# Four-layer graph network: 42 target nodes per pair of tiles in the message layer, edge runs in halves, edge features in two transfers

## What was changed

Message layer. `QW = 42` target nodes are taken for each pair of tiles, from 10 nodes further on for each pair, so that three parts of 42 nodes fill 126 partitions, and one matmul takes the place of three. The transposed one-hot is no longer made from the other one-hot: relative targets are stored as int16 rows in DRAM in the block ahead, a transfer spreads the rows of a group over 126 partitions, and VectorE compares. The sums use one-hots of 42 columns (72 for the first tile). The number of passes is computed anew (`qcnt`).

```diff
+    QW, QSTEP = P // 3, 10
+    QK, QLAST = 3 * QW, QSTEP * (U // 2 - 1)
+    QWIDE = QLAST + QW
 ...
-                        at = eng.value_load(basek_i[0:1, g:g + 1], min_val=0, max_val=NP)
+                        eng.wait_ge(q["ohTs"], k * NG + g + 1)
+                        eng.dma_start(rel_row[g % 2], rel_dram[g * U:(g + 1) * U, :].rearrange("(a u) e -> a (u e)", a=1).to_broadcast([QK, GE])).then_inc(q_rel[g % 2], 16)
+                        at = eng.value_load(qk_i[0:1, g:g + 1], min_val=0, max_val=NP + QW)
                         eng.wait_ge(q["pre"], k * NG + g + 1)
-                        eng.dma_start(qwin[g % 2][:, :], qtable[bass.ds(at, P), :]).then_inc(q_win[g % 2], 16)
+                        for h in range(U // 2):
+                            eng.dma_start(qwin[g % 2][0:QK, h, :], qtable[bass.ds(at + QSTEP * h, QW), :].rearrange("n (t f) -> (n t) f", f=F)).then_inc(q_win[g % 2], 16)
 ...
-                        nc.scalar.activation(flat(ohb[s % 2]), flat(oh32[s]), ACT.Copy).then_inc(q["ohb"], 1)
 ...
-                            last = nc.vector.tensor_scalar(oh32[s][:, u, :], iotak[:, :], dstrel[:, g, u:u + 1],
-                                                           None, ALU.is_equal)
+                            wide = QW if u else QWIDE
+                            last = nc.vector.tensor_scalar(oh32[s][:, u, 0:wide], iota_x[:, 0:wide],
+                                                           rel_own[:, g * U + u:g * U + u + 1], None, ALU.is_equal)
 ...
-                        nc.vector.tensor_copy(flat(ohT_sb), flat(ohT_ps)).then_inc(q["ohTs"], 1)
+                        nc.vector.tensor_scalar(flat(ohT[r]), rel_row[r], k_col[0:QK, :], None, ALU.is_equal).then_inc(q["ohTs"], 1)
 ...
-                        for u in range(U):
-                            last = nc.tensor.transpose(ohT_ps[:, u, :], ohb[r][:, u, :], identb[:, :])
 ...
-                            for part in range(3):
-                                last = nc.tensor.matmul(ps23[:, u, 0:F], ohT_sb[:, u, :], qwin[r][:, part * F:(part + 1) * F],
-                                                        start=False, stop=part == 2)
+                            last = nc.tensor.matmul(ps23[:, u, 0:F], ohT[r][:, u, :], qwin[r][0:QK, u // 2, :], start=False, stop=True)
 ...
-                            nc.tensor.matmul(ps[0:F, 0:P], h32[r][:, u * F:(u + 1) * F], oh32[s][:, u, :], start=(u == 0), stop=(u == U - 1))
+                            first_node, wide = QSTEP * (u // 2), QW if u else QWIDE
+                            nc.tensor.matmul(ps[0:F, first_node:first_node + wide], h32[r][:, u * F:(u + 1) * F], oh32[s][:, u, 0:wide], start=(u == 0), stop=(u == U - 1))
```

The block ahead of it gets a chain of 24 steps on VectorE, before its first chunk, with transposes on TensorE between them (cut here):

```diff
+                eng.wait_ge(t_link, 2)
+                for c in range(FULL + 1):
+                    wide = P if c < FULL else REST
+                    last = nc.tensor.transpose(ps67[0:wide, c, :], flat(dstrel[:, :, :])[:, c * P:c * P + wide], ident[:, :])
+                last.then_inc(t_pe, 1)
+                eng.wait_ge(t_link, 5)
+                nc.tensor.transpose(ps45[0:1, CB, :], t_max, ident[:, :])
+                nc.tensor.transpose(ps23[0:1, CB, :], t_min, ident[:, :]).then_inc(t_pe, 1)
+                eng.wait_ge(t_link, 16)
+                nc.tensor.matmul(ps67[:, CB, 0:1], ones_row[0:1, :], low_off, start=True, stop=True).then_inc(t_pe, 1)
 ...
+                tlink = Chain(eng, t_link, 0, 24)
+                tlink(nc.vector.tensor_tensor(dstrel[:, :, :], dstrel[:, :, :], u_step.unsqueeze(1).to_broadcast([P, NG, U]), ALU.subtract))
+                tlink(nc.vector.tensor_reduce(t_max, rel_far, AX.X, ALU.max))
+                tlink(nc.vector.tensor_reduce(t_min, flat(dstrel[:, :, :]), AX.X, ALU.min))
+                eng.wait_ge(t_pe, 1)
+                tlink(nc.vector.tensor_scalar(rel_rows[:, 0:FULL * P], flat(ps67[:, 0:FULL, :]), BIG, None, ALU.min))
 ...
+                eng.wait_ge(t_pe, 3)
+                tlink(nc.vector.tensor_copy(off_t, ps67[:, CB, 0:1]))
```

```diff
-                fetch_runs(step["tile"])
-                eng.wait_ge(s_fetch, 16 * NV)
-                fetch_runs(step["start"])
+                for h in range(2):
+                    fetch_runs(h, step["tile"])
+                for h in range(2):
+                    eng.wait_ge(s_fetch[h], 16 * HV)
+                    fetch_runs(h, step["start", h])
```

```diff
-                eng.dma_start(ea6.rearrange("p g c -> p (g c)"), ea6_dram[:, :]).then_inc(s_back, 16)
+                eng.dma_start(ea_flat[:, 0:FIRST_EA], ea6_dram[:, 0:FIRST_EA]).then_inc(s_back, 16)
 ...
                 for c in range(NEARLY, NCH):
                     store_table(c)
+                eng.dma_start(ea_flat[:, FIRST_EA:], ea6_dram[:, FIRST_EA:]).then_inc(s_rest, 16)
                 eng.wait_ge(stored, 16 * NCH)
-                eng.wait_ge(s_back, 48)
 ...
+                    if g == EA_FIRST:
+                        eng.wait_ge(s_rest, 16)
```

More of the change, by code:

```diff
@@ L8, in build @@
     mats = list(mats_dram)
-    fp32, bf16, fp16, i32 = mybir.dt.float32, mybir.dt.bfloat16, mybir.dt.float16, mybir.dt.int32
+    fp32, bf16, fp16, i32, i16 = mybir.dt.float32, mybir.dt.bfloat16, mybir.dt.float16, mybir.dt.int32, mybir.dt.int16
     ALU, ACT, AX = mybir.AluOpType, mybir.ActivationFunctionType, mybir.AxisListType
@@ L28, in build @@
     MISS = 4096.0
+    QW, QSTEP = P // 3, 10
+    QK, QLAST = 3 * QW, QSTEP * (U // 2 - 1)
+    QWIDE = QLAST + QW
+    MAXQ = -(-N // QW) + 2
+    BIG = 16384.0
+    assert QLAST < QW and QWIDE + QW <= P and MAXQ <= 2 * P and NP + QLAST < BIG / 2 and U % 2 == 0
     WN, VW = 5, 25
@@ L169, in build @@
         eaT = [second(2 * P, bf16)[0:KE, :].rearrange("p (h e) -> p h e", h=2) for i in range(2)]
-        qwin = [second(3 * F, bf16) for i in range(2)]
+        qwin = [second(U // 2 * F, bf16).rearrange("p (h f) -> p h f", f=F) for i in range(2)]
+        iota_x = second(QWIDE)
+        u_step, third, k_col, off_t, t_max, t_min = [small[:, at:to] for at, to in
+                                                           ((40, 40 + U), (48, 49), (49, 50), (50, 51), (52, 53), (53, 54))]
+        s_max, s_min, low, low_off, far_max, count_f = [small[0:1, 54 + i:55 + i] for i in range(6)]
+        qk_i, qcnt = second(NG)[0:1, :].bitcast(i32), sb("qcnt", [1, 1], i32)
         tail = spare[:, NB * F:NP]
@@ L243, in build @@
         assert NT * FE + 3 * UH * F <= NB * F
-        tmin, tmax, cover = small[:, 28:29], small[:, 29:30], small[:, 30:31]
+        tmin, tmax, cover = small[:, 28:29], small[:, 29:30], small[:, 30:32]
         ok, k_f, s_f, top, far = [small[0:1, 33 + i:34 + i] for i in range(5)]
@@ L248, in build, with by_window, run_w, run_of @@
         assert NG <= P
-        s_first, s_sign, s_fetch, kw_link = sem("s_first"), sem("s_sign"), sem("s_fetch"), sem("kw_link")
+        s_first, s_sign, kw_link = sem("s_first"), sem("s_sign"), sem("kw_link")
+        s_fetch = [sem(f"s_fetch{h}") for h in range(2)]
         windows_ps = [(ps01, ps67[:, 0:4, :]), (ps45, ps67[:, 4:8, :])]
         cover_ps, ok_ps = ps23[0:1, 1, 0:1], ps23[:, 2, 0:1]
[L253 to L258, removed]
+        HV = NV // 2
+        def by_window(ap, h):
+            return ap[0:NVT, h * HV * P:(h + 1) * HV * P].rearrange("p (v e) -> p v e", e=P)
+        def run_w(ap, h):
+            return ap[0:NVT, h * HV * P:(h + 1) * HV * P]
+        def run_of(column, h):
+            return runs_i[0:NVT, :].rearrange("p (v e c) -> p v e c", e=P, c=2)[:, h * HV:(h + 1) * HV, :, column]
         def bank_of(ps, v):
@@ L286, in less, with edge_weights @@
                     eng.sem_inc(s_less, 1)
+                def edge_weights(link):
+                    eng.wait_ge(s_w, 16 * (2 + len(mats) + len(BIAS_ROW) + len(cols) + PARTS * UH))
+                    eng.wait_ge(s_sel, 6)
+                    link(nc.vector.tensor_copy(w6[:, :, :], wf))
+                    link(nc.vector.tensor_tensor(wm, wf, w6[:, :, :], ALU.subtract))
+                    link(nc.vector.tensor_scalar(wpart, w6[:, :, :], rowsel[:, 0:1], None, ALU.mult))
+                    link(nc.vector.tensor_copy(w6[:, :, :], wm))
+                    link(nc.vector.tensor_tensor(wf, wm, w6[:, :, :], ALU.subtract))
+                    link(nc.vector.scalar_tensor_tensor(out=wpart, in0=w6[:, :, :], scalar=rowsel[:, 1:2], in1=wpart, op0=ALU.mult, op1=ALU.add))
+                    link(nc.vector.tensor_copy(w6[:, :, :], wf))
+                    link(nc.vector.scalar_tensor_tensor(out=wpart, in0=w6[:, :, :], scalar=rowsel[:, 2:3], in1=wpart, op0=ALU.mult, op1=ALU.add))
+                    link(nc.vector.tensor_copy(w6[:, :, :], wpart))
                 eng.wait_ge(s_const, 7)
@@ L353, in _, with to_bound @@
-                link(nc.vector.tensor_scalar(start_f[0:NVT, :], start_f[0:NVT, :], float(E - P), None, ALU.min))
-                link(nc.vector.tensor_copy(start_i[0:NVT, :], start_f[0:NVT, :]))
-                step["start"] = link.n
```

(103 more changed lines are left out.)

128 lines of the change are left out of this document (70 added, 58 removed).

## The computation

```python
def _mlp(h, W, b, gamma, beta):
    h = relu(h @ W + b)
    mu, var = h.mean(axis=0), square(h - h.mean(axis=0)).mean(axis=0)
    return gamma * (h - mu) * rsqrt(var + EPS) + beta
node_feat = _mlp(x, W_node, b_node, g_node, beta_node)
edge_feat = _mlp(edge_attr, W_edge, b_edge, g_edge, beta_edge)
row, col = edge_index                     # src, dst
message = concatenate([x[row], x[col], edge_feat], axis=1)
message = _mlp(message, W_msg, b_msg, g_msg, beta_msg)
return segment_sum(message, col, num_segments=6250) + node_feat
```

## The kernel as it stood

| | |
|---|---|
| median of 3 runs | 3925.98 us (3925.44 to 3929.87) |
| profiled execution, its own time | 3921.98 us |
| its span | 3920.2 us |
| mean granted TensorE clock | 0.797 of full |
| busy over the span | PE 74%, GpSimd 67%, VectorE 41%, ScalarE 30% |
| span 2800 to 3000 us | 200 us, PE 168.3 busy, GpSimd 151.5 (160 instructions), granted clock 0.82, DMA share 0.20 |
| span 3000 to 3840 us | 840 us, PE 751.7 busy, GpSimd 634.2 (670 instructions), granted clock 0.84, DMA share 0.20 |

### Profiler output for the unedited kernel

How to read it: one execution, slowest core, us unless ns; L and a number is a source line. 1 busy time by engine, 2 the same in 40 slices (tenths; PEclk the granted TensorE clock), 3 DMA queues, 4 the chain that set the end, 5 groups by cost and what they waited for, 6 DMA issues and landing times. The chain is left out here.

```text
span 3920.2 us, 63682 instructions
## 1 busy us (share of the span) xinstructions
PE 2892.5 (74%) x23462; PEld 2761.6 (70%) x23462; DVE 1599.8 (41%) x4664; ACT 1188.2 (30%) x1927; POOL 2623.5 (67%) x2640
## 2 busy tenths in 40 slices
PE   1699997996999799554444444444699898898896
PEld 0488887996998799554444444344599888888886
DVE  5799972333233233432222222224643333333334
ACT  3555550001000000222222222223444444444443
POOL 3575547776776777377777777773377777777771
PEclk9699998997999899776555555665798888888885
DMA  4354456775677577411111111110321121111211
GB/s 138 130 191 185 185 197 204 269 269 181 223 275 244 195 252 272 131 38 39 39 39 39 39 39 39 39 39 19 84 50 48 48 48 48 48 48 48 49 48 32
DMA packets 177090, 445.94 MB, mean 114 GB/s; under 512 B 68901, under 2 KB 115386, under 8 KB 156946
## 3 DMA queue, kind: packets, MB, share of 16 engines
q1 hardware_dynamic: 93332, 293.68, 20.4%
q0 software_dynamic: 83456, 148.23, 15.0%
HBM read 350.21 MB, written 91.50 MB: 113 GB/s over the span
## 5 line engine op out<-in xcount | busy, mean ns | idle before, releaser
L736 POOL DMA_INDIRECT work_all<-parts_dram,idx_all x832 | 869.4, 1045 | 355.4 <-issue 246.2
L1217 PE MATMUL ps<-arena 128*125 128x288 bf16 x7448 | 1076.1, 291 | 19.8 <-POOL arena L717 19.8
L1706 POOL DMA_INDIRECT arena<-table,idx_all x832 | 787.7, 947 | 358.5 <-issue 252.3
L1305 POOL DMA_INDIRECT arena<-table,idx_all x832 | 811.4, 975 | 285.3 <-issue 234.3
L1217 PEld LDWEIGHTS ps<-arena 128*125 128x125 bf16 x7448 | 951.7, 140 | 47.1 <-POOL arena L717 21.5
L1454 PE MATMUL ps<-arena 128*96 128x128 f32 x1664 | 371.0, 415 | 571.4 <-DMA arena<-table,idx_all 571.4
L1454 PEld LDWEIGHTS ps<-arena 128*96 128x96 f32 x1664 | 342.7, 274 | 588.3 <-issue 460.8
L1876 PE MATMUL ps<-M,arena 96*128 96x96 f32 x1664 | 411.0, 345 | 99.5 <-DVE arena L1815 96.7
L553 DVE TENSOR_TENSOR aggX<-aggX,ps 96x128 f32 x208 | 58.5, 281 | 808.8 <-PE ps L1454 786.8
L1876 PEld LDWEIGHTS ps<-M,arena 96*128 96x128 f32 x1664 | 309.6, 232 | 104.3 <-issue 102.8
L1093 PE MATMUL ps<-arena,spare 128*128 128x245 bf16 x950 | 284.8, 306 | 24.3 <-ACT arena L785 16.0
(11 more groups left out here) (341 smaller groups left out, 4447.6 us busy)
## 6 DMA issues: line engine op xcount, KB each, us to landing
arena<-blocks_dram SPq DMA_DIRECT2D x114, 1568.0 KB
blocks_dram<-arena SPq DMA_DIRECT2D x38, 1568.0 KB, 5.8
arena<-table,idx_all POOLq DMA_INDIRECT x1664
parts_dram<-arena SPq DMA_DIRECT2D x28, 504.0 KB, 3.1
work_all<-parts_dram,idx_all POOLq DMA_INDIRECT x832
arena<-qtable SPq DMA_DIRECT2D x104, 72.0 KB
ea_dram<-arena SPq DMA_DIRECT2D x1, 4992.0 KB, 13.2
arena<-ea_dram SPq DMA_DIRECT2D x1, 4992.0 KB
```

Source lines behind the costliest of these rows:

```text
L736: eng.indirect_dma_start(out=gat_rows[kk % 3][:, u, :], out_offset=None, in_=parts_dram[:, :], in_offset=bass.IndirectOffsetOnAxis(ap=idx_ ...
L1217: last = nc.tensor.matmul(apply_ps[n % 2][0:w, :], blk[m % 3][:, b, 0:w], Hs[:, b, :], start=b == 0, stop=b == NB - 1)
L1305: eng.indirect_dma_start(out=rows[g % NROW][:, u, :], out_offset=None, in_=table[:, :], in_offset=bass.IndirectOffsetOnAxis(ap=idx_all[:, ...
L1706: eng.indirect_dma_start(out=rows[g % NROW][:, u, :], out_offset=None, in_=table[:, :], in_offset=bass.IndirectOffsetOnAxis(ap=idx_all[:, ...
```

## Expected

The prediction took GpSimd's issue of the gathers to set the message layer's pace, and summed 3926 - 10 - 8 + 10 - 1.5 = 3916 us, with 3902 to 3936 us in 8 of 10 cases.

## Timing with the edit

The kernel now needs 2.4% more time.

The changed kernel takes 4022.37 us (median of 8 runs, 4018.41 to 4026.68) against 3925.47 us (3923.34 to 3929.87) for the kernel before: a ratio of 1.0245, 95% interval 1.0234 to 1.0256, so about 97 us slower. The profiled execution took 4026.21 us at a span of 4024.4 us.

The account below looks back on a forecast made before the run.

Parts of the forecast that it names:

- The gathers set the pace, so TensorE's saving becomes idle time: Message layer: GpSimd's 832 gather issues, 1040 us together, set the pace and stay, so nearly all TensorE saving becomes idle time.
- About 1.5 us less behind the last gather, from shorter sums: End of the message layer: shorter sums behind the last gather save only about 1.5 us.
- The first block, fetched in halves, 10 us less: First block: second round of fetches follows the first without a gap, other work fills waits; about 10 us less.
- Ahead of the third layer, 8 us less: Between last node rows (1615.0 us) and first gather (1627.4 us): no big edge transfer to wait for, about 8 us less.
- The chain of 24 steps ahead of the message layer, 10 us more: Before the first products: five passes, twenty small steps and three TensorE exchanges delay them by about 10 us.
- The way to the other side: Message layer: int16 comparison and row-target broadcast slow GpSimd issues by 3%, some 30 us, giving 3945 us; slower had chance 0.19.

## Review

### Why the prediction was wrong

The prediction was 3916 us, faster, and the kernel took 4022.4 us. The main cause: with the sums' one-hots cut from 128 to 42 columns, TensorE's granted clock stays at its half level (0.50, 1.2 GHz) through the whole message layer, where it was 0.84 in the mean before. At that level a group of eight tiles costs TensorE 10.86 us (one group of the timeline), more than the 10.0 us that GpSimd needs to issue its gathers, so the gathers slow down to TensorE's pace: one group's every 10.7 us in the mean (1112.1 us over 104 groups). With the wide one-hots alone put back, the clock was 0.68 and the kernel took 3928.6 us (ratio 1.0007 to before), so this one part of the change carries 94 of the 97 us. The other way round, with the transposes and three target matmuls a tile put back but the sums left narrow, the clock was 0.59 and the kernel took 4063.8 us. Narrow VectorE comparisons and narrow TensorE sums were put back together, and why the narrow stream doesn't get the clock stays open.

Step by step:

- **The gathers set the pace, so TensorE's saving becomes idle time.** The first half was right for the kernel before (1040 us of issue, 264 us of VectorE waiting for gathers). The second half is the step that failed. It took the lengths of TensorE's instructions as fixed, and they were those of a clock at 0.84. TensorE had 10.5% idle time from 3000 to 3840 us; after the change it had none, with a third fewer instructions. This term of the sum was put at 0 and measured +72.1 us.
- **About 1.5 us less behind the last gather, from shorter sums.** Measured 30.4 us more (113.3 against 82.9 us from its start to the end). Once TensorE is the pace, groups queue up before it and still have to be finished when the last gather is issued. The term had the wrong sign for the same reason.
- **The first block, fetched in halves, 10 us less.** Right in mechanism: GpSimd's 8.29 us of waiting between the two rounds are gone; its last VectorE step ends 9.0 us earlier, and the next block's first GpSimd instruction starts 8.4 us earlier (74.98 against 83.40 us).
- **Ahead of the third layer, 8 us less, since the edge features' large transfer isn't awaited.** Right for the gap itself. The gap between the last node rows and the first gather shrank from 12.4 to 4.8 us, 7.6 us. Of the first block's gain only 2.8 us was left there, though: the last node rows were ready at 1612.2 in place of 1615.0 us. Most of the rest went in the layers between, whose indirect transfers start 7.1 us earlier (148.2 in place of 155.3 us) and whose last starts only 2.8 us earlier (1574.0 in place of 1576.8 us); one profile of each kernel doesn't show why. Together the first gather starts 10.4 us earlier, not 18.
- **The chain of 24 steps ahead of the message layer, 10 us more.** Measured 10.2 us: the bias copy was 9.0 us earlier and the products behind it 1.15 us later. The three side terms cancel: the message layer's first gather starts 1.7 us later than before, where the three terms sum to 8 us earlier.
- **The way to the other side: GpSimd slowed by 3%, some 30 us, 3945 us in all.** Slower was right, but this named the wrong engine. In the changed kernel a gather's issue takes 945 ns in the mean against 947. Only where the gathers are the pace again, with the wide sums, does it show 956 ns and about 8 us over all, and issuing the int16 comparison three times a group left that at 958 ns.

So even where the gathers are the pace, the forecast of 3916 us was too low: the kernel with the wide sums, which keeps all the rest of the change, takes 3928.6 us, no faster than before.

What could have been read beforehand: the clock in the kernel before was not steady. It was 0.50 when the message layer began, rose to 1.00, and from then on fell back again and again, as between 2940 and 2950 us and between 2970 and 2980 us; in the third layer, where TensorE has little to do between gathers, it was 0.55 in the stretch from 2000 to 2400 us:

```profile
2000.00:2400.00 400.00, 177.91 (x1020) 170.84 (x1020) 95.33 (x390) 106.42 (x195) 304.61 (x314) 0.55 0.16 39
...
2940.00:2950.00 10.00, 9.84 (x69) 9.77 (x70) 3.30 (x13) 4.11 (x5) 7.56 (x8) 0.52 0.20 48
...
2960.00:2970.00 10.00, 7.60 (x90) 7.35 (x90) 4.27 (x15) 4.22 (x6) 7.62 (x8) 1.00 0.20 47
2970.00:2980.00 10.00, 9.95 (x68) 9.91 (x69) 3.35 (x12) 4.02 (x5) 7.62 (x8) 0.50 0.21 48
```

A kernel whose TensorE is near its pace at a clock of 0.84 has to be priced at 0.50 too. At the half clock the narrow sums save little. The 16 matmuls of the sums take 2.52 us from start to start against 3.47 us for wide ones at the same clock, in the kernel before:

```profile
3837.01 3.63 PE L1890 MATMUL ps<-TAB 128*96 128x128 f32 x16
...
3840.48 1.44 PE L1892 MATMUL ps<-arena,work_all 128*96 128x1 f32 x16
```

The 16 matmuls of one column that follow the narrow sums take 2.57 us at the half clock, as long as those of 42, so the columns no longer set the length there; each of these matmuls has its own weight load, which the change left as it was. Wide ones at full clock take 1.78 us. Cutting two thirds of the columns saved 27% at equal clock and cost 42% with the clock that came with it.

In the changed kernel TensorE is busy 840.00 of 840.00 us at a granted clock of 0.50. The Trainium skill's page "TensorE: Matmul & The Clock Gate" says, in its Part 1 on the clock gate, that the half rate is the default and that sustained activity of TensorE releases it. Its table "Why this matters for your kernels" advises keeping TensorE busy continuously. The trace doesn't agree for this stream. By that rule the changed kernel would have had the full clock and been paced by the gathers: the same steps took some 6 us a group at the full clock in the other runs (an estimate: 2.5 us for the edge-feature and target matmuls, 0.6 for the bf16 ones ahead of the sums, 1.6 for narrow sums, 1.3 for those of one column), well under the 10.0 us of the gathers.

### What to carry to other kernels

When a change thins out TensorE's stream (narrower moving operands, the same weight loads), price every stage that TensorE nearly paces at the half clock as well, and look at the granted clock of the stretch ahead of the busy share. Busy at 100% is no sign of the full clock. A saving on TensorE where another engine is the pace has nothing to win and can lose both the clock and the pace; leave such an operand wide, or measure that part alone before it is merged with others.

### What the runs showed of the hardware

- A TensorE that was busy 840.00 of 840.00 us stayed at a granted clock of 0.50, with alternating weight loads and matmuls of 42 to 128 columns and of 1 column. The clock was 0.50 in every stretch of 10 us from 2800 to 3950 us.
- Which work is added decides: 16 more bf16 matmuls of 96 columns in each group, in between the target products, left the clock at 0.50 (4152.5 us). Eight more bf16 transposes of 128 columns in a row, ahead of the edge-feature matmuls, lifted it to 0.55 and made the kernel about 15 us faster (4007.6 us). Both together gave 0.59 (4063.8 us). The sums 98 to 128 columns wide gave 0.68 (3928.6 us), with all three 0.79 (3930.4 us). The Trainium skill's page "TensorE: Matmul & The Clock Gate" says, in its Part 4 on transposes, that the full clock doesn't engage for transpose mode. The run with added transposes doesn't bear that out as a rule, though the matmuls next to them may have had their part: the clock rose there behind eight transposes and eight matmuls of 128 columns.
- With the wide sums put back, the gathers took 956 ns each in place of 947, and 1048.1 us in place of 1040.0 from the first start to the last. Three int16 comparisons a group in place of one left that at 958 ns; the new transfers were not tried alone.
